# First cells of a GNN kernel written beside its edges and in the second iteration, two edge groups joined ahead, edge columns made on ScalarE

**Profile.** The page is one execution under the profiler, slowest core; times in us unless marked ns, Lnnn a source line. Parts: engine busy times, 40 slices in busy tenths (PEclk is TensorE's granted clock), DMA queues, the critical chain, the costliest instruction groups (busy, mean ns, idle before and its releaser), DMA issues.

```text
span 2173.0 us, 53854 instructions
## 1 busy us (share of the span) xinstructions
PE 1860.2 (86%) x16333; PEld 1424.5 (66%) x16333; DVE 1478.9 (68%) x7456; ACT 1040.8 (48%) x2381; POOL 1531.2 (70%) x1574
## 2 busy tenths in 40 slices
PE   5899888888888888898888898888988988888877
PEld 5577666666666666666666666666666666666766
DVE  7588776766766766766766776767676767777521
ACT  6566454545444554544544544544544545545300
POOL 7577777777777777777777777777777777777100
PEclk9999999999999999999998999999999999999889
DMA  7345444444445445445445445445446446445894
GB/s 210 82 143 150 130 133 125 133 123 134 128 119 147 127 118 144 138 117 148 132 124 153 138 118 158 131 124 163 119 138 168 118 137 174 121 135 156 313 363 172
DMA packets 282986, 320.86 MB, mean 148 GB/s; under 512 B 158059, under 2 KB 220693, under 8 KB 282694
## 3 DMA queue, kind: packets, MB, share of 16 engines
q1 hardware_dynamic: 225656, 211.42, 31.9%
q0 software_dynamic: 50016, 102.53, 17.6%
q10 hardware_dynamic: 7022, 3.42, 0.5%
HBM read 273.05 MB, written 44.15 MB: 146 GB/s over the span
## 4 chain that ended last, share of the span: by engine, by line
POOL 59%; issue 19%; PE 15%; DVE 3%; DMA 3%; ACT 1%; POOLq 0%; DVEq 0%; ACTq 0%
POOL work L572 59%; DMA work<-y_table,src_rows 3%; PE bank L1400 2%; PE bank L1392 2%; PE cell_banks L1409 2%; PE bank L1422 2%; PE cell_banks L1579 2%; PE bank L1579 1%; PE bank L1612 1%; DVE cell_hot L809 1%; DVE low_hot L812 0%; PE bank L1380 0%; PE bank L1515 0%; DVE stats L639 0%; PE bank L1379 0%
## 5 line engine op out<-in xcount | busy, mean ns | idle before, releaser
L572 POOL DMA_INDIRECT work<-y_table,src_rows x1531 | 1491.4, 974 | 481.6 <-issue 459.2
L809 DVE TENSOR_SCALAR cell_hot<-cell_key,cell_of 128x392 bf16<-128x392 f16 x2352 | 649.8, 330 | 14.6 <-PE cell_banks L1409 7.8
L1400 PE MATMUL bank<-work,wu_cat 128*128 128x512 f32 x766 | 456.5, 680 | 236.9 <-DMA work<-y_table,src_rows 236.4
L1241 ACT ACTIVATE cells<-cell_banks 128x784 fp8e4<-128x784 f32 x392 | 323.1, 824 | 566.7 <-PE cell_banks L1409 566.7
L1392 PEld LDWEIGHTS bank<-wm_bot,work 128*128 128x128 f32 x3126 | 448.8, 207 | 202.9 <-issue 202.9
L1409 PE MATMUL cell_banks<-cell_hot,low_hot 128*128 128x392 bf16 x2352 | 477.3, 340 | 9.5 <-DVE low_hot L812 9.3
L812 DVE TENSOR_SCALAR low_hot<-iota_b,key_low 128x128 bf16<-128x128 bf16 x2352 | 482.9, 277 | 0.0
L1392 PE MATMUL bank<-wm_bot,work 128*128 128x128 f32 x3126 | 449.0, 291 | 0.0
L1227 ACT ACTIVATE msgs<-bank 128x512 f32<-128x512 f32 x391 | 233.6, 597 | 414.7 <-PE bank L1400 400.2
L1422 PEld LDWEIGHTS bank<-hot,msgs 128*128 128x128 f32 x3126 | 403.9, 193 | 31.0 <-issue 5.7
L1422 PE MATMUL bank<-hot,msgs 128*128 128x48 f32 x3126 | 387.6, 267 | 2.8 <-DVE aggT L823 2.8
(11 more groups left out here) (247 smaller groups left out, 1197.0 us busy)
## 6 DMA issues: line engine op xcount, KB each, us to landing
work<-in_edges_T SPq DMA_DIRECT2D x195, 512.0 KB
adjacency<-cells SPq DMA_DIRECT2D x47, 784.0 KB
work<-y_table,src_rows POOLq DMA_INDIRECT x1531
keys<-in_pairs SPq DMA_DIRECT2D x784, 3.0 KB
work<-adjacency SPq DMA_DIRECT2D x15, 784.0 KB, 9.5
aggT<-adjacency SPq DMA_DIRECT2D x9, 784.0 KB, 8.7
spare<-adjacency SPq DMA_DIRECT2D x9, 784.0 KB, 9.8
hT<-adjacency SPq DMA_DIRECT2D x8, 784.0 KB, 8.2
```

Source lines behind the costliest of these rows:

```text
L572: pool.indirect_dma_start(gathered[n][:, t, :], None, table[:, :], bass.IndirectOffsetOnAxis(ap=src_rows[:, q, n * GT + t:n * GT + t + 1], ...
L809: dve.tensor_scalar(cell_hot[:, w % HB, t, :], cell_key[:, :], cell_of[:, q, w, t:t + 1], None, ALU.is_equal)
L1241: act.activation(cells[:, q, :, 2 * p:2 * p + 2, :].rearrange("p a w d -> p w a d"), pair.rearrange("p w (a d) -> p w a d", d=SUB), ACT.Co ...
L1400: pe.matmul(pm[n % 2][:, 0:c * D], ident, gathered[n][:, 0:c, :].rearrange("p t f -> p (t f)"), start=False, stop=True).then_inc(joined, 1)
```

**Timings so far.**

| | us |
|---|---|
| median of 3 runs | 2176.18 (2171.94 to 2179.37) |
| the profiled execution, its span | 2175.42, 2173.0 |
| TensorE busy | 1860.2 (86%) |
| GpSimd busy (POOL) | 1531.2 (70%) |
| VectorE busy (DVE) | 1478.9 (68%) |
| ScalarE busy (ACT) | 1040.8 (48%) |

**Reference program.**

```python
h = relu(layernorm(x))                                   # 6250 x 128
msg = relu(concat([h[src], edge_attr_128]) @ W_msg + b_msg)   # 200000 x 128
mean_msg = segment_sum(msg, dst) / maximum(counts, 1)
u = concat([h, mean_msg]) @ W_upd + b_upd
x = x + relu(layernorm(u) * gamma + beta + h)
h = relu(layernorm(x))
# src, dst with self-loops; norm = deg**-0.5 at both ends
c = relu(segment_sum((h @ W1)[src] * norm, dst) + b1)    # 6250 x 16
x = x + segment_sum((c @ W2)[src] * norm, dst) + b2
```

**Modification.** Iteration 0's cells are divided up: pairs 0 and 1 are made inside `begin()` on VectorE, pairs 2 to 5 in the loop of iteration 0, and pairs 6 and 7 in the first step of iteration 1. `begin()` on TensorE also multiplies and joins groups 0 and 1 of iteration 1. SyncE loads edges ahead of keys in iteration 0. The edges' columns move from one VectorE comparison per group to ScalarE, for all iterations but the first: |column number - place| for each tile, then relu(1 - that) for the group.

```diff
@@ -265,6 +265,8 @@
         COLUMNS = 12
         DEG_DVE, U_DVE, U_ACT, U_PE = 4, 12, 5, 3
         SLOTS = 4
+        hot_apart = sem("m_hot_distances")
+        FIRST_HOTS = NG

         def over_iterations(eng, emit):

@@ -280,15 +282,29 @@
                 return [0] * NG
             return LAST_GROUPS + [0] * (NG - LG) if is_last(k) else [GT] * NG

+
+        FIRST_PAIRS, LATER_PAIRS = 2, 2
+        JOINED_AHEAD = 2
+
         def pairs_at(k, n):

-            return [n] if k < NT - 1 else [[0, 1], [2, 3], [4], [5], [6], [7], [], []][n]
+
+            if k < 0:
+                return [(0, p) for p in range(FIRST_PAIRS)]
+            if k == 0:
+                p = FIRST_PAIRS + n
+                return [(0, p)] if p < PAIRS - LATER_PAIRS else []
+            if k == 1:
+                return [[(0, p) for p in range(PAIRS - LATER_PAIRS, PAIRS)], [(1, 0)], [(1, 1), (1, 2)], [(1, 3)],
+                        [(1, 4)], [(1, 5)], [(1, 6)], [(1, 7)]][n]
+            return [(k, p) for p in ([n] if k < NT - 1 else [[0, 1], [2, 3], [4], [5], [6], [7], [], []][n])]

         def pairs_before(k, n):

-            if n == 0:
-                return [(k - 1, PAIRS - 1)] if k else []
-            return [(k, p) for p in pairs_at(k, n - 1)]
+            return pairs_at(k, n - 1) if n else pairs_at(k - 1, NG - 1)
+
+        def is_joined_ahead(k, n):
+            return k == 1 and n < JOINED_AHEAD

         def after(k, q, i, n):

@@ -445,11 +461,13 @@
                     for c in range(NS):
                         if is_last(k):
                             break
-                        if c < 2:
+                        if k and c < 2:
                             load_keys(k + 1, 1 - q, range(c * PAIRS, (c + 1) * PAIRS))
                         sp.wait_ge(products, k * NG + (c + 1) * SG)
                         sp.sem_inc(stood, 1)
                         load_edges(k + 1, c)
+                        if not k and c < 2:
+                            load_keys(1, 1, range(c * PAIRS, (c + 1) * PAIRS))
                         if c == 1 and k % QT == QT - 1 and k > QT:
                             load_columns(k // QT - 1)
                         if c == 1 and k == 2:
@@ -631,6 +649,13 @@
                             statistics_x(n + 2)
                         if n < NG:
                             edge_hots(0, 0, 0, n)
+                        if n == NG - 1:
+                            for m in range(4, COLUMNS):
+                                find_columns(0, 0, 0, m)
+                            dve.wait_ge(columns, COLUMNS)
+                        if n in (NG, NG + 1):
+                            for w in range((n - NG) * FIRST_PAIRS, (n - NG + 1) * FIRST_PAIRS):
+                                one_hots(0, 0, w)
                     dve.wait_ge(s_w, 16 * 9)

                 def statistics(b):
@@ -744,6 +769,9 @@
                     loc = dst_loc[:, q, :]
                     if m == 0:
                         dve.wait_ge(dst_in[q], i * 16 + 16)
+                        if k >= 2:
+
+                            dve.wait_ge(hot_ready, (k - 1) * NG)
                         ins = dve.tensor_tensor(loc.rearrange("p (s t) -> p s t", s=NS),
                                                 dst_rows[:, q, :].rearrange("p (s t) -> p s t", s=NS),
                                                 wide(firsts_f[:, bass.ds(k, 1), :].rearrange("p a s -> p (a s)"),
@@ -979,7 +1007,7 @@
                     split_z(k, n, j)
                     column_batches(k, n, j)
                     next_columns(k, q, i, n, j)
-                    if (n, j) == (1, 0) and has_degree(k):
+                    if (n, j) == ((3, 0) if k == 1 else (1, 0)) and has_degree(k):
                         add_tally(k - 1, 1 - q)

                 def emit(k, q, i):
@@ -987,21 +1015,17 @@
                     dve.sem_inc(stood, 1)
                     for n in range(NG):
                         between(k, q, i, n, 0)
-                        windows = [2 * p + u for p in pairs_at(k, n) for u in range(2)]
-                        for w in windows[0::2] if len(windows) < 4 else windows[0:2]:
-                            one_hots(k, q, w)
+                        windows = [(b, 2 * p + u) for b, p in pairs_at(k, n) for u in range(2)]
+                        for b, w in windows[0::2] if len(windows) < 4 else windows[0:2]:
+                            one_hots(b, b % 2, w)
                         between(k, q, i, n, 1)
-                        ahead = after(k, q, i, n)
-                        if ahead and ahead[0]:
-                            edge_hots(*ahead)
                         between(k, q, i, n, 2)
-                        for w in windows[1::2] if len(windows) < 4 else windows[2:4]:
-                            one_hots(k, q, w)
+                        for b, w in windows[1::2] if len(windows) < 4 else windows[2:4]:
+                            one_hots(b, b % 2, w)
                         between(k, q, i, n, 3)

                 begin()
-                for m in range(4, COLUMNS):
-                    find_columns(0, 0, 0, m)
+
                 def end_updates():

                     pair = range(2)
@@ -1227,6 +1251,20 @@
                     act.activation(msgs[:, n % HB, 0:c, :], pm[n % 2][:, 0:c * D].rearrange("p (t f) -> p t f", f=D),
                                    ACT.Relu).then_inc(msgs_ready, 1)

+                def edge_hots(k, q, i, n):
+
+                    c = groups_of(k)[n]
+                    at_least(act, scattered, k * NG + (n + 1 - HB))
+                    act.wait_ge(columns, k * COLUMNS + 1)
+                    for t in range(c):
+                        last = act.activation(hot[:, n % HB, t, :], iota[:, 0:SPAN], ACT.Abs,
+                                              bias=dst_loc[:, q, n * GT + t:n * GT + t + 1], scale=-1.0)
+                    last.then_inc(hot_apart, 1)
+                    act.wait_ge(hot_apart, k * NG + n + 1 - FIRST_HOTS)
+                    at_least(act, hot_ready, FIRST_HOTS)
+                    act.activation(hot[:, n % HB, 0:c, :], hot[:, n % HB, 0:c, :], ACT.Relu, bias=ones[:, 0:1],
+                                   scale=-1.0).then_inc(hot_ready, 1)
+
                 def copy_pair(k, q, i, p):

                     act.wait_ge(half_done, k * WINDOWS + (2 * p + 2))
@@ -1280,6 +1318,9 @@
                     for n, c in enumerate(groups_of(k)):
                         if c and k:
                             messages(k, n, c)
+                        ahead = after(k, q, i, n)
+                        if ahead and ahead[0]:
+                            edge_hots(*ahead)
                         for b, p in pairs_before(k, n):
                             copy_pair(b, b % 2, b // 2, p)
                         update(k, n)
@@ -1344,14 +1385,18 @@
                             multiply(u - 1)
                         if 7 <= u < 10:
                             sum_samples(range((u - 7) * SAMPLES // 3, (u - 6) * SAMPLES // 3))
-                    for n in range(NG + 2):
+                    for n in range(NG + JOINED_AHEAD):
                         if n < NG:
                             turn_x(n)
                             multiply_edges(0, 0, 0, n)
+                        else:
+                            multiply_edges(1, 1, 0, n - NG)
                         if n >= 2:
                             scatter(0, n - 2)
                         if n < NG:
                             join_x(n)
+                        else:
+                            join(1, 1, 0, n - NG)

                 def sum_samples(of):

@@ -1467,7 +1512,7 @@
                 def emit(k, q, i):
                     for n in range(NG):
                         ahead = after(k, q, i, n)
-                        if ahead and not ahead[0]:
+                        if ahead and (not ahead[0] or is_joined_ahead(ahead[0], ahead[3])):
                             ahead = None
                         if ahead:
                             multiply_edges(*ahead)
```

**Forecast.** The prediction took GpSimd's gathers to bound the kernel. It took 9 us off 2176.2 us for the smaller hole at the start and counted nothing for the columns' move: 2167 us, range 2157 to 2177.

**After the run.** The changed kernel takes 2150.9 us, median of 4 runs (2149.44 to 2153.18), against 2174.06 us for the kernel before in the same rounds. The profiled execution took 2152.12 us (span 2150.1).

What follows compares the result with a forecast made beforehand.

Steps and rivals of the forecast that it cites:

- GpSimd is the bound: Where the change acts and after it, GpSimd sets the pace, hardly waiting later, so the start's 9 us should reach the end.
- The columns' move to ScalarE counts for nothing: Per group: 1.4 us more on ScalarE, 11 us an iteration, on an engine busy 48%; nothing counted for TensorE's lag.
- The hole of 13.7 us in GpSimd's work at the start: After the gather at 91.49 us: joining groups 0 and 1 ahead leaves about 4.5 us idle, so 9 us go.
- The join of group 2: At the start, behind the first iteration's last cells and their product: expected at about 107 us, with GpSimd supplied to 102.5.
- The one-hot factors of four windows: On VectorE at the start, 1.2 us a window: four made in idle time before 80 us, twelve others by 102 us.
- The way to slower: ScalarE's longer queue: 0.1 us more in half of 391 groups, 20 us lost, 2187 us; slower by over 0.3%: chance 0.11.

**Why the prediction was right on the side and wrong in size and reason.**

**The main cause.** The kernel runs at the pace of GpSimd's gathers, and the change made them shorter: 1531 gathers took 1491.4 us before and 1470.6 us after, 20.8 us of the 22.8 us between the two profiled spans. They were longer before because VectorE compared 192 columns for the edges once per group, an instruction that reads two tensors, and a gather that started beside it had to wait. In the kernel before, 394 gathers overlapped a comparison and were together 24.6 us longer than at 944 ns each; in the changed kernel hardly any comparison is left to meet. With the comparison moved to ScalarE and nothing else changed, the kernel took 2153.5 us against 2171.3, with gathers at 959 ns instead of 974. With the new schedule alone it took 2168.5 us, with gathers at 973 ns. And with the old kernel kept whole, only a write of one column and a wait for it put ahead of each comparison, it took 2149.9 us against 2171.2: the pause alone did as much as the move, about half of it through gathers that meet a comparison.

The side came out right, but mostly by a part of the change that the forecast had put at nothing. The start, from which it expected all of its 9 us, gave about 3 us (1 to 6).

- *GpSimd is the bound, one gather every 1.25 us, and what it gains reaches the end.* Right, and it is why the gain is so large. In the traces the last gather starts 21.7 us earlier, and the span is 22.8 us shorter.
- *The columns' move to ScalarE counts for nothing.* This step failed, and it is the main one. The forecast looked for a price on ScalarE and found room there, which was right: ScalarE went from 48% to 71% busy, the four narrow activations and the wider one took about 1.45 us a group in the trace (1.00 + 0.45; the estimate was 1.4), and GpSimd's pace did not suffer. It did not look at what the instruction did on VectorE to the engine that sets the pace; that was worth 18 us. The sign was in the page: 974 ns on average for a gather whose undisturbed length in the timeline is 0.94 us. The 30 ns between them, times 1531, are 46 us that no row of waits shows, since a held gather counts as busy. In the kernel before, the 380 gathers (of 1467, the third iteration to the last but one) that overlapped a comparison took 1008 ns on average, the others 963.
- *The hole of 13.7 us in GpSimd's work at the start shrinks to 4.5 us, and 9 us go.* This step failed too. The eight gathers released early did follow at once, but ended at 108.1 us instead of 102.5: an earlier stretch of TensorE ran at its lower clock in the profiled execution (gather 32 was 3.1 us late), and three gathers beside VectorE's one-hot factors took 1.56 to 2.06 us. The join of group 2, forecast to be done at about 107 us (the forecast's own terms add up to 106.2), began only at 115.92 us. The hole came back as 9.67 us, and gather 72 started 1.3 us later than before instead of 9 us earlier. The step missed a chain: the edge product of group 2 waits for the bank of group 0, that for group 0's message, and that message stood on ScalarE behind the copies of six pairs, until 106.14 us. TensorE waited 3.95 us there and then worked part of the stretch at the lower of its two clock levels, 1.2 GHz (granted clock 0.67 as a mean over 100 to 110 us, after it had been busy for only 6.68 of the 10 us before). The one-hot factors of four windows, which were to be made before 80 us, were made from 84.45 us on, since in VectorE's order they stand behind a sum that waited 5.89 us for TensorE. With the comparison still on VectorE, the new schedule left a hole of 8.89 us.
- *The way to slower, a group that takes 0.1 us more because ScalarE's queue grows.* It didn't come: from 110 to 1980 us ScalarE was busy for 77% of the time, 3.8 us of a group's 5 where 4.1 were forecast, and TensorE still waited 213.4 us for gathered rows, so GpSimd stayed ahead.

**What stays open.** The wait and the comparison were varied; the way in which the chip arbitrates wasn't measured by itself. With the write and the wait ahead of each comparison, gathers that met no comparison also became shorter (952 ns against 963), and this is nearly half of what the gathers gained; with the columns on ScalarE they hardly did (960). Whether that is a shift of VectorE's other work against the gathers or the pause itself wasn't tried. A second comparison without a pause cost 47 us, where taking away the first gained 18: beside the `u_sb` operation of the node update the first made an early gather about 0.27 us longer and the second another 0.57 us, which its own 0.35 us doesn't explain. The changed kernel still loses 25.3 us to gathers longer than 944 ns, 23.3 us of it in gathers that start while VectorE makes `cell_hot`; no run took these away.

**What to carry to other kernels.**

When GpSimd's indirect DMAs set the pace, compare their mean length with that of an undisturbed one, and multiply the difference by their number: this is time that no wait shows. Look at what VectorE runs at the moment they start: here a two-input instruction reached without a pause cost most, and long rows of one-input ones held gathers too. Moving the two-input instruction to ScalarE, or only letting VectorE finish and pause ahead of it, was worth 1% here. And a head start for the pacing engine is worth what the next wait leaves of it: follow the chain to the next buffer that it needs, through the queues of all engines, before counting it.

**What the runs showed of the hardware.**

- A gather at 0.94 us was held while VectorE ran unbroken into two-input comparisons: 1.18 us beside one, 1.64 us beside two back to back of 0.35 us each, 1.91 us where two more two-input operations stood around the two. When VectorE had paused just before, the gather kept 0.94 us, and the comparison took 0.42 us instead of 0.36.
- A gather that started 60 to 260 ns ahead of a comparison mostly got through: 18 of 28 were at most 18 ns longer. The ten others were 399 to 463 ns longer; eight of them had started 36 to 87 ns into a two-input operation of 128 columns that ran straight into the comparison. With a pause ahead of the comparison a gather that started 87 ns into that operation was only 130 ns longer.
- Two inputs are not needed to hold a gather. Beside unbroken rows of `cell_hot` and `low_hot`, comparisons of one 16-bit tensor with a column of scalars, gathers took up to 2.06 us, and on average those that started during `cell_hot` in the changed kernel were 49 ns longer (477 gathers).
- The Trainium skill, page "SBUF — State Buffer", section "SBUF: two separate sides", says that VectorE and GpSimd share a pair of SBUF ports as an exclusive lock, taken by a VectorE instruction in a two-port mode, or by one with two SBUF inputs against a GpSimd operation that reads SBUF, and that whichever starts first keeps it for the whole instruction. The traces agree in that the later one pays, with the numbers above; no run here shows in which mode `cell_hot` ran. They differ in one point: back-to-back instructions held gathers for longer than one instruction, 0.40 us and more beside an operation of 0.34 us with a comparison behind it and 0.97 us with two, so an instruction's end was no opening for GpSimd unless VectorE paused.
- More work made the kernel faster: 383 extra statistics of about 0.28 us, each with a wait of VectorE for it ahead of the comparison, took VectorE from 1478.9 to 1602.7 us busy and the kernel from 2171.3 to 2152.9 us.
